# Head rows of the second attention: eight transfers of 16 rows a head in place of four of two times 16

### Which function is being tuned?

```python
def _L1_attn_ref(x, Wq, bq, Wk, bk, Wv, bv, Wo, bo):          # x: 2 x 512 x 256
    q = split_heads(x @ Wq + bq)                               # 2 x 16 heads x 512 x 16
    k = split_heads(x @ Wk + bk)
    v = split_heads(x @ Wv + bv)
    attn = jnp.einsum('bhqd,bhkd->bhqk', q, k) / jnp.sqrt(jnp.float32(HEAD_DIM))
    alibi = -slopes[:, None, None] * (Tx - 1 - jnp.arange(Tx, dtype=jnp.float32))[None, None, :]
    attn = attn + alibi
    attn = jnp.where(causal, attn, jnp.finfo(jnp.float32).min)
    p = jax.nn.softmax(attn, axis=-1)
    out = jnp.einsum('bhqk,bhkd->bhqd', p, v).transpose(0, 2, 1, 3).reshape(Bx, Tx, C)
    return out @ Wo + bo
...
xn = _layernorm(x, axis=-1)
x = x + _L1_attn_ref(xn, ...) + _L1_ffn_ref(xn, ...)
```

### Which lines change?

The four row sets of the queries and the four of the keys are fetched by a transfer each. The wait of the scores counts nine transfers a head instead of five.

```diff
     logits_copied = sem("logits_copied")
+    HEAD_LOADS = 9
...
         alibi_rows = alibi_scratch[head:head + 1].rearrange("o k t -> (o k) t")
-        for n in range(2):
-            at = slice(2 * n * HD1, 2 * (n + 1) * HD1)
-            for tile, source in ((q4, scratch[0, n:n + 1, rows, :].to_broadcast([2, HD1, T])),
-                                 (k4, scratch[1, :, rows, :])):
+        for n in range(4):
+            at = slice(n * HD1, (n + 1) * HD1)
+            for tile, source in ((q4, scratch[0, n // 2, rows, :]), (k4, scratch[1, n % 2, rows, :])):
                 sp.dma_start(tile[at, slot, :].bitcast(F32), source).then_inc(rows_loaded[slot], 16)
...
-                    pe.wait_ge(rows_loaded[slot], 5 * 16 * (head // SLOTS + 1))
+                    pe.wait_ge(rows_loaded[slot], HEAD_LOADS * 16 * (head // SLOTS + 1))
```

### Where does the old version spend its time?

The page is one execution under the profiler, slowest core; times in us unless marked ns, Lnnn a source line. Parts: engine busy times, 40 slices in busy tenths (PEclk is TensorE's granted clock), DMA queues, the critical chain, the costliest instruction groups (busy, mean ns, idle before and its releaser), DMA issues. The chain is left out here.

```text
span 1029.8 us, 14822 instructions
## 1 busy us (share of the span) xinstructions
PE 863.2 (84%) x4997; PEld 713.5 (69%) x4997; DVE 479.0 (47%) x1187; ACT 366.2 (36%) x792; POOL 365.1 (35%) x399
## 2 busy tenths in 40 slices
PE   5689999999999998564384746659889999999998
PEld 4578888888888887543252533435578888888887
DVE  5636666665666665661351322414443333333333
ACT  1225555555555554321141322325232222222221
POOL 6104435152343513760000000000047676767673
PEclk9899999999999999867566765868999999999999
DMA  8021101010100000111401010010000101010101
GB/s 280 1 59 49 30 13 39 2 41 0 41 24 17 6 4 1 36 62 63 148 13 53 23 45 39 29 52 5 1 31 32 62 31 61 31 61 31 61 31 41
DMA packets 21164, 42.38 MB, mean 41 GB/s; under 512 B 2630, under 2 KB 9446, under 8 KB 21128
## 3 DMA queue, kind: packets, MB, share of 16 engines
q1 hardware_dynamic: 21128, 41.92, 12.1%
HBM read 36.54 MB, written 5.37 MB: 41 GB/s over the span
## 5 line engine op out<-in xcount | busy, mean ns | idle before, releaser
L1589 POOL TENSOR_TENSOR weighed<-gated_up,expert_weight 128x512 f32<-128x512 f32 x64 | 98.4, 1538 | 380.3 <-DVE gated_up L1716 351.9
L270 POOL TENSOR_SCALAR probs<-probs,recip 128x512 f32<-128x512 f32 (+3 forms) x128 | 65.8, 534 | 248.8 <-DVE recip L254 248.8
L1444 DVE CUSTOM_DVE_ANT_0 bank<-bank,mask_row 128x512 f32<-128x512 f32 (+3 forms) x128 | 59.1, 524 | 155.8 <-PE bank L1319 155.7
L1716 DVE TENSOR_TENSOR gated_up<-bank,silu_gate 128x512 f32<-128x512 f32 x64 | 44.3, 692 | 173.4 <-ACT silu_gate L1690 173.4
L1319 PE MATMUL bank<-k_rows,q_rows 66*128 66x512 f32 (+3 forms) x128 | 41.3, 457 | 96.5 <-DMA k_rows<-alibi_rows 65.7
L1319 PEld LDWEIGHTS bank<-k_rows,q_rows 66*128 66x128 f32 x128 | 29.8, 261 | 121.7 <-DMA k_rows<-alibi_rows 76.6
L1690 ACT ACTIVATE silu_gate<-bank 128x512 f32<-128x512 f32 x64 | 38.3, 598 | 196.4 <-PE bank L34 196.4
L233 ACT ACTIVATE probs<-bank,neg_max 128x512 f32<-128x512 f32 (+3 forms) x128 | 66.4, 525 | 40.7 <-DVE neg_max L248 38.1
L1406 ACT ACTIVATE q_rows<-bank 10x512 fp32r<-10x512 f32 x32 | 18.7, 585 | 171.1 <-PE bank L1328 171.1
L248 DVE CUSTOM_DVE_ANT_0 bank<-bank,mask_row 128x512 f32<-128x512 f32 (+3 forms) x128 | 60.6, 516 | 33.3 <-PE bank L34 31.7
L402 DVE SCALAR_TENSOR_TENSOR qk_T_lo<-bank,biases,qk_T_hi 128x512 fp32r<-128x512 f32 x64 | 47.5, 749 | 37.2 <-ACT qk_T_hi L399 37.2
(11 more groups left out here) (265 smaller groups left out, 2539.1 us busy)
## 6 DMA issues: line engine op xcount, KB each, us to landing
w_raw<-in_w_gate_up SPq DMA_DIRECT2D x16, 512.0 KB, 3.4
qk_raw<-in_w_qk SPq DMA_DIRECT2D x16, 256.0 KB, 2.6
w_raw<-in_w_down SPq DMA_DIRECT2D x16, 256.0 KB, 3.5
q_rows<-head_rows SPq DMA_DIRECT2D x32, 128.0 KB
k_rows<-head_rows SPq DMA_DIRECT2D x32, 128.0 KB
v_raw<-in_w_v SPq DMA_DIRECT2D x8, 256.0 KB, 2.8
expert_v<-in_expert_v SPq DMA_DIRECT2D x2, 1024.0 KB, 8.0
expert_o<-in_expert_o SPq DMA_DIRECT2D x2, 1024.0 KB, 11.8
```

Of the source, the lines that this page charges most:

```text
L270: pool.tensor_scalar(row, row, self.recip[:, u % 2, q:q + 1], 1.0, ALU.mult, ALU.mult)\
L1444: dve.tensor_tensor_reduce(SCORE_BANK[q], SCORE_BANK[q], mask_row[:, S - (q + 1) * P:S], -1.0, FLT_MAX, ALU.add, ALU.min, neg_max[:, u % 2 ...
L1589: pool.tensor_tensor(weighed[:, k % 2, :], gated[:, k % 2, :], weight, ALU.mult)\
```

### How long did it take before?

| | |
|---|---|
| time, median of 3 runs (lowest to highest) | 1028.18 us (1026.54 to 1032.2) |
| the profiled execution: its time, its span | 1031.61 us, 1029.8 us |
| granted TensorE clock, mean over the span | 0.904 |
| TensorE busy | 863.2 us (84%) |
| VectorE, ScalarE, GpSimd busy | 479.0, 366.2, 365.1 us |
| DMA queue of SyncE, share of 16 engines' span | 12.1%, 41.92 MB |

### Did it help?

Run time went down by 8.8%.

The changed kernel takes 939.45 us (936.05 to 942.63, 4 runs) against 1029.68 us (1026.54 to 1032.2, 4 runs) for the kernel before: ratio 0.9125, 95% interval 0.9075 to 0.9174. Its profiled execution took 942.01 us, with a span of 940.2 us, 89.6 us less than before.

The account below looks back on a forecast made before the run. Transfers, not TensorE, were taken to bound the kernel where heads are fetched. Savings of 67 us in the loop and 13 us for the first four heads make 80, of which 78 kept: 950 us, range 934 to 972.

Parts of the forecast that it names:

- Two engines, then sixteen: Head fetches: today's transfers use two DMA engines at 51 GB/s; sixteen plain rows should spread over sixteen, with the same bytes.
- SyncE's issue as the new pace: Head fetches: nine issues instead of five, 0.52 us each with a gap, set 4.7 us a head in place of 10.26.
- the slot: Head fetches: a slot's load starts only after an earlier unit's transposed scores, so 78 us of the 80 is kept.
- The period of four heads: Loop, three groups of four heads, 60.06 us each, four heads taking 41: 12 x (10.26 - 4.7) = 67 us saved.
- The first four heads: End of the block before, with four stores: 40 issues of 0.52 us take 21 in place of 34.5, 13 us less.
- The sum: Whole kernel: 67 us in the loop and 13 us before it make 80, of which 78 is kept: 950 us.
- The way to the other side: Head fetches: 2.6 us per transfer, or 16 rows on one engine; 20.5 us a head, 1150 us; slower by over 0.5%: 0.03.

### Why was the prediction right?

**The main cause.** The gain comes from the number of DMA engines that a transfer uses. The kernel before moved the 520 KB of a head's rows at 51 GB/s, on two of the sixteen engines, which made 10.26 us a head. TensorE waited for them at each of the twelve heads fetched in the loop, 65.7 us in all, now 10.8. It also waited 25.5 us, now 9.9, for the end of the block before, in which SyncE issues the first four heads: there single issues took up to 5.14 us in place of 0.6. What decides is the leading dimension of the source, the one that changes slowest as it is walked: with the kernel before's five transfers a head, but the 16 rows leading instead of the two parts, the time fell from 1028.45 us (the kernel before beside these runs) to 915.45 us; with the nine small transfers of the change, but each walked as two sets of eight rows, so led by a two, it was 1028.88 us, with heads 10.27 us apart. The runs show this for 2 and 16 and for the side that is read; the side that is written led with 16 or 32 partitions in all of them.

**Two engines, then sixteen: right.** The forecast read two engines from the DMA share of 0.13, and the small packets confirm it. If each engine that a transfer uses adds one small packet, 64 head transfers (four for each of 16 heads) on two engines replaced by 128 on sixteen give 128 x 16 - 64 x 2 = 1,920 more. The profile counts 4,550 under 512 B where it was 2,630, which is 1,920. The other forms fit as well: +896 for 64 transfers on sixteen, +128 for 128 on two, +960 where only the keys' 64 transfers went to sixteen and the queries' 32 stayed on two. The Trainium skill's page "DMA: Bandwidth & Descriptors", section "Why a DMA increments its semaphore by 16 and not by 1", takes the largest count up to 16 that divides the slowest dimensions of both sides, and says that each engine used ends with one write to the semaphore; the counts and the share of 0.13 agree with both.

**SyncE's issue as the new pace: right in part, and mis-sized.** The forecast let nine issues set the pace, 0.52 us each with its gap, 4.7 us a head. A plain transfer of 16 rows took 0.42 us plus a gap of 0.04 to 0.05, and with the cheaper first query and alibi transfers a head is issued in 3.9 us (550.50 to 554.41). The scores of successive heads did not come that fast, but 5.0 us apart on average (556.78 to 571.69 is three steps). A slot is free only after transposed scores of an earlier unit: the fourth head's load starts at 564.85, right behind them, and its scores wait 1.72 us for it. And TensorE ran part of this at the lower level of its clock: one step took 6.0 us without any wait. That 5.0 lies so near 4.7 is luck: the issue was taken 0.8 us a head too dear, and what made up for it was priced at 2 us in all (the slot) or not at all (the clock).

**The period of four heads: 2.3 us too long in the forecast.** The time from the first issue of one group of four heads to that of the next was 60.06 us; the forecast made it 37.8 (60.06 less 4 x 5.56), and it is 35.48 (550.50 to 585.98). From the first issue to the first head's scores it took 13.2 us (593.23 to 606.39), now 6.3 (550.50 to 556.78): 6.9 less, where the forecast had 5.6. The three steps between heads fell by 15.9 us, forecast 16.7. The rest of the period, taken as unchanged, fell from 16.1 (637.16 to 653.29) to 14.3 us (571.69 to 585.98), 1.8 less, though TensorE had no pause in either: the granted clock was 0.77 there and is 0.88. The forecast left the clock out of its sum. In the kernel before it was 0.64 on average in the 8 us in which TensorE stood still before the first head of a group (598 to 606) and 0.56 in the 31 us that follow, in which four matmuls of scores took 1.54 us and not the 0.90 of the full clock. With fewer waits the clock over the stretch of scores rose from 0.69 to 0.81, and TensorE's own work in it fell by 20.6 us beside 55.4 us of idle time.

**The first four heads: 13 us forecast, 15.7 measured.** The 36 issues of heads took 15.7 us (465.77 to 481.45) instead of the 19 that 0.52 us would make; the block's end came at 484.71 in place of 500.43.

**The sum.** The forecast kept 78 us of 80 and gave 950 us; the span fell by 89.6, 15.7 before the scores and 75.3 in them, less 1.4 us lost elsewhere. The time of 939.45 us lies inside the range of 934 to 972. The way to the other side, a price of 2.6 us per transfer or 16 rows on one engine, did not occur: eight transfers of rows a head, each led by a two, took the same time as four.

### What carries over to other kernels?

When TensorE waits for transfers and the DMA share stands still at a small multiple of a sixteenth, count engines before bytes: a leading dimension of two in the source, from a broadcast or from two stacked parts, held a transfer to two engines here. The cure is the order of dimensions rather than smaller transfers: with rows leading and the parts inside, which permutes rows of the contraction alike on both sides, five transfers a head beat nine by 21.5 us. With five, SyncE issues a head in 3.0 us (463.12 to 466.15) in place of 3.9, which fits, though no run shows that this alone makes the difference. Where a wait went here, the clock rose as well (0.69 to 0.81 over the scores, and 20.6 us less of TensorE's own work), so add to the waits removed some of the slow matmuls around them.

### What did the runs show that was not expected?

- The issue of a transfer went by its form more than by its rows: 0.42 us for 16 plain rows, 0.59 us for the same 16 rows led by a two, 0.59 us for 32 rows with rows leading, 0.32 to 0.46 us for 128 plain rows when nothing stalls. The transfer in front counts too: the first of a head's query transfers, also 16 plain rows, took 0.30 us where it came right behind the two rows of alibi. The runs do not tell why.
- The issue of the two rows of alibi took 0.43 us behind transfers of 0.59 us and 0.28 us behind those of 0.42 (also where only the keys were fetched by 16 rows), though it is the same transfer in all kernels. Its own form does not explain that; it stays open.
